# Weights loaded and split in three parts, a separate order for the first batch with scores ahead of values, and an early output projection in the tail

**Trace summary.** One profiled execution on the slowest core, in us unless ns is written; L12 is line 12 of the kernel. 1 busy time (PEld: TensorE's weight loads), 2 busy tenths in 40 slices (PEclk: granted clock), 3 DMA queues, 4 the chain that ended last, 5 costly groups with the idle time before them and its releaser, 6 DMA issues.

```text
span 2623.5 us, 67560 instructions
## 1 busy us (share of the span) xinstructions
PE 2572.5 (98%) x20352; PEld 2359.4 (90%) x20352; DVE 2139.7 (82%) x5329; ACT 1855.7 (71%) x4454; POOL 2060.9 (79%) x2503
## 2 busy tenths in 40 slices
PE   5999999999999999999999999999999999999996
PEld 4999999999999999999999999999999999999995
DVE  5888878888888888788888888887888888888885
ACT  4777677776777776777767777777776677777774
POOL 5787778877778887788777788877887787888774
PEclk9999999999999999999999999999999999999999
DMA  3001000001001010000010010100000100001100
GB/s 146 29 18 32 28 28 24 18 30 32 24 24 32 16 32 28 28 24 20 28 32 24 24 32 16 32 28 28 24 22 26 32 25 26 29 16 32 28 20 9
DMA packets 57247, 75.19 MB, mean 29 GB/s; under 512 B 4992, under 2 KB 39296, under 8 KB 57216
## 3 DMA queue, kind: packets, MB, share of 16 engines
q1 hardware_dynamic: 57216, 74.81, 9.2%
HBM read 66.40 MB, written 8.39 MB: 29 GB/s over the span
## 4 chain that ended last, share of the span: by engine, by line
PE 96%; DVE 1%; DMA 0%; issue 0%; ACT 0%; POOL 0%; SPq 0%; POOLq 0%; DVEq 0%; ACTq 0%
PE ps_work L614 34%; PE ps_o L734 19%; PE ps_pt L719 18%; PE ps_work L707 15%; PE ps_work L668 8%; PE ps_work L677 1%; PE ps_work L647 1%; DMA probs<-wv_t_dram 0%; DVE probs L1166 0%; PE ps_work L673 0%; DVE pt_lo L1177 0%; SPq L347 0%; ACT probs L897 0%; POOL probs L488 0%; DVE kv_out L1097 0%
## 5 line engine op out<-in xcount | busy, mean ns | idle before, releaser
L488 POOL TENSOR_SCALAR probs<-probs,recips 128x512 f32<-128x512 f32 x1024 | 711.8, 707 | 191.5 <-DVE recips L1173 191.2
L1177 DVE TENSOR_TENSOR pt_lo<-ps_pt,pt_hi 128x512 fp32r<-128x512 f32 x1024 | 671.7, 682 | 163.1 <-ACT pt_hi L904 158.7
L897 ACT ACTIVATE probs<-probs,neg_max 128x512 f32<-128x512 f32 x1024 | 734.5, 722 | 64.3 <-DVE neg_max L1166 62.4
L904 ACT CAST pt_hi<-ps_pt 128x512 fp32r<-128x512 f32 x1024 | 560.0, 591 | 298.6 <-PE ps_pt L719 287.4
L1166 DVE CUSTOM_DVE_ANT_1 probs<-ps_work,mask_sb 128x512 f32<-128x512 f32 x960 | 618.6, 683 | 71.0 <-PE ps_work L707 67.9
L719 PE MATMUL ps_pt<-ident,probs 128*128 128x128 f32 x4096 | 557.2, 275 | 6.8 <-POOL probs L488 3.4
L734 PE MATMUL ps_o<-pt_hi,v_hl 128*128 128x256 f32 x2048 | 536.9, 295 | 1.1 <-DVE pt_lo L1177 1.1
L719 PEld LDWEIGHTS ps_pt<-ident,probs 128*128 128x128 f32 x4096 | 455.8, 141 | 74.5 <-issue 52.8
L734 PE MATMUL ps_o<-pt_lo,v_hl 128*128 128x256 f32 x2048 | 507.9, 281 | 0.0
L734 PEld LDWEIGHTS ps_o<-pt_hi,v_hl 128*128 128x128 f32 x2048 | 386.5, 189 | 36.4 <-issue 34.7
L734 PEld LDWEIGHTS ps_o<-pt_lo,v_hl 128*128 128x128 f32 x2048 | 388.5, 190 | 0.0
(11 more groups left out here) (105 smaller groups left out, 5935.1 us busy)
## 6 DMA issues: line engine op xcount, KB each, us to landing
mask_sb<-mask_dram SPq DMA_DIRECT2D x128, 256.0 KB, 3.5
x_sb<-x_dram SPq DMA_DIRECT2D x32, 256.0 KB, 2.7
side_raw<-side_t_dram SPq DMA_DIRECT2D x32, 256.0 KB, 3.9
scr_b<-ctx_t_dram SPq DMA_DIRECT2D x32, 256.0 KB, 2.7
out_dram<-y SPq DMA_DIRECT2D x32, 256.0 KB, 2.1
probs<-wq_t_dram SPq DMA_DIRECT2D x1, 1024.0 KB, 5.1
o_t<-wk_t_dram SPq DMA_DIRECT2D x1, 1024.0 KB, 7.3
wo_sb<-wgk_t_dram SPq DMA_DIRECT2D x1, 1024.0 KB, 9.3
```

The lines of the kernel that those rows point to most:

```text
L488: nc.gpsimd.tensor_scalar(p, p, recips[:, h % RING, t:t + 1], 1.0, ALU.mult, ALU.mult).then_inc(norm_done, 1)
L897: nc.scalar.activation(p, p, ACT.Exp, bias=neg_max[:, h % RING, t:t + 1], scale=-1.0, accum_out=sums[:, h % RING, t:t + 1]).then_inc(exp_d ...
L904: nc.scalar.copy(pt_hi[:, h % 2, 2 * k:2 * k + 2, :], ps_pt[:, k, :, :]).then_inc(pthi_done, 1)
L1177: V.tensor_tensor(pt_lo[:, h % 2, 2 * k:2 * k + 2, :], ps_pt[:, k, :, :], pt_hi[:, h % 2, 2 * k:2 * k + 2, :].bitcast(F32), ALU.subtract). ...
```

**Timings so far.**

| what | value |
|---|---|
| time, median of 3 runs | 2624.91 us (2624.47 to 2627.22) |
| the profiled execution's own time | 2625.27 us |
| its span | 2623.5 us |
| TensorE matmuls busy | 2572.5 us (98%), 20352 instructions |
| VectorE busy | 2139.7 us (82%) |
| ScalarE busy | 1855.7 us (71%) |
| GpSimd busy | 2060.9 us (79%) |
| mean granted TensorE clock | 0.996 of full |

**Reference program.**

```
x = x + xattn(layernorm(x), side, mask, ctx)
#   k = [side @ Wk.T + bk, ctx @ Wgk.T + bgk]; v = [side @ Wv.T + bv, ctx @ Wgv.T + bgv]
#   q = z @ Wq.T + bq;  att = q k.T / 8, -inf where masked;  att = softmax(att)
#   returns (att @ v, heads side by side) @ Wo.T + bo
x = x + ffn(layernorm(x))
#   xq = (x_bf16 / s_in) as e4m3; kq = (kernel / s_k) as e4m3
#   returns (xq @ kq) * (s_in * s_k) + bias
```

**Patch.** The five weights are loaded in three column parts each: heads 0 to 3, heads 4 to 7, heads 8 to 15. Each part has its own semaphores and its own place in a buffer that is not yet in use, and is split by itself. The biases of queries and keys have a semaphore of their own. The prologue makes `zt`, `q`, `k0`, `k1`, then the first scores, then `v1` and `v0`. The first batch has its own instruction order on the four compute engines, in which the second and third parts of the weights are split. For the last batch, the output projection of pairs 0 to 4 is put among the last heads, of pairs 5 and 6 behind the products of head 15, and of pair 7 last. In the tail, VectorE takes the scaling, the bias and the residual sum that GpSimd did, and each half of the last batch's output is stored by itself.

```diff
-PROLOGUE = [("zt_next", 0), ("q", 0), ("k0", 0), ("v0", 0), ("k1", 0), ("v1", 0)]
+PROLOGUE = [("zt_next", 0), ("k0", 0), ("q", 0), ("k1", 0), ("v0", 0), ("v1", 0)]
 WO = ("wo0_prev", "wo1_prev")
 PREV = WO + ("xq_prev", "ff_prev")
 K_KINDS = ("k0", "k1")
@@ -92,10 +92,13 @@
     ("q", 0): 2, ("k0", 0): 0, ("v0", 0): 1, ("k1", 0): 2, ("v1", 0): 0,
 }
 KV_TURN = {chunk: i % KV_RING for i, chunk in enumerate(chunk for chunk in CHUNKS if chunk[0] in KV)}
-TAIL = [(kind, 0) for kind in PREV]
+TAIL = [("xq_prev", 0), ("ff_prev", 0)]
+TAIL_BANK = (0, 2)
 FIRST = [chunk for chunk in CHUNKS if chunk[0] not in PREV]
 LAST = [chunk for chunk in CHUNKS if chunk[0] in PREV or chunk[1] > 0]
-assert [chunk for chunk in CHUNKS if chunk[0] in KV][-4:] == PROLOGUE[2:]
+KV_PROLOGUE = [chunk for chunk in PROLOGUE if chunk[0] in KV]
...
+    def turn(self, chunk):
+        return KV_PROLOGUE.index(chunk) if self.chunks is PROLOGUE else KV_TURN[chunk]
...
+        w_loaded = {n: [sem(f"w_loaded_{n}{part}") for part in range(3)] for n in names}
+        w_hi_done = {n: [sem(f"w_hi_done_{n}{part}") for part in range(3)] for n in names}
+        w_split = {n: [sem(f"w_split_{n}{part}") for part in range(3)] for n in names}
...
+        W_COLS = [slice(0, GW), slice(GW, 2 * GW), slice(2 * GW, H * DK)]
+        probs_flat = probs[:].rearrange("p a b c -> p (a b c)")
+        o_t_flat, wo_flat, y_flat = (w[:].rearrange("p a b -> p (a b)") for w in (o_t, wo_sb, y))
+        W_STAGE = {
+            ("q", 0): (probs_flat, 0),
+            ("k", 0): (probs_flat, 1),
+            ("gk", 0): (probs_flat, 2),
+            ("v", 0): (o_t_flat, 0),
+            ("gv", 0): (o_t_flat, 1),
+            ("k", 1): (wo_flat, 0),
+            ("gk", 1): (wo_flat, 1),
+            ("q", 1): (wo_flat, 2),
+            ("v", 1): (wo_flat, 3),
+            ("gv", 1): (y_flat, 0),
+            ("q", 2): (o_t_flat, 2),
+            ("k", 2): (wo_flat, 0),
+            ("gk", 2): (wo_flat, 2),
+            ("v", 2): (o_t_flat, 0),
+            ("gv", 2): (wo_flat, 0),
+        }
+        def stage(n, part):
+            flat, at = W_STAGE[n, part]
+            width = W_COLS[part].stop - W_COLS[part].start
+            return flat[:, at * DT * GW:at * DT * GW + DT * width].rearrange("p (t n) -> p t n", t=DT)
+        W_NEEDED = {"q": ["q"], "k0": ["k", "gk"], "k1": ["k", "gk"], "v0": ["v"], "v1": ["gv"]}
...
-            load_weight("q")
             load_side(0)
-            load_weight("k")
-            load_weight("gk")
+            load_weight("k", 0)
+            load_weight("gk", 0)
             load_ctx(0)
-            load_const(qk_bias[:, 0, :], bq)
-            load_const(qk_bias[:, 1, :], bk)
-            load_const(qk_bias[:, 2, :], bgk)
-            load_const(s_in_col, row(s_in, 1))
-            load_const(s_k_col, row(s_k, 1))
-            load_const(v_bias[:, 0, :], row(bv, H * DK))
-            load_const(v_bias[:, 1, :], row(bgv, H * DK))
+            load_weight("q", 0)
+            load_const(qk_bias[:, 0, :], bq, biases_loaded)
+            load_const(qk_bias[:, 1, :], bk, biases_loaded)
+            load_const(qk_bias[:, 2, :], bgk, biases_loaded)
+            load_const(s_in_col, row(s_in, 1), biases_loaded)
+            load_const(s_k_col, row(s_k, 1), biases_loaded)
             load_mask(0, 0)
-            load_const(bo_rows[:], row(bo, D))
-            load_const(fb_rows[:], row(ffn_bias, D))
-            load_const(xq[:].rearrange("p (t n) -> p t n", t=DT), ffn_w.rearrange("(t p) n -> p t n", p=P))
+            load_weight("v", 0)
+            load_weight("gv", 0)
+            load_const(v_bias[:, 0, :], row(bv, H * DK), v_bias_loaded)
+            load_const(v_bias[:, 1, :], row(bgv, H * DK), v_bias_loaded)
+            load_weight("k", 1)
+            load_weight("gk", 1)
+            load_weight("q", 1)
+            load_weight("q", 2)
+            load_weight("v", 1)
+            load_weight("gv", 1)
             load_mask(0, 1)
-            load_weight("v")
-            load_weight("gv")
-            sp.wait_ge(w_split, names.index("gk") + 1)
+            load_const(bo_rows[:], row(bo, D), rows_loaded)
+            load_const(fb_rows[:], row(ffn_bias, D), rows_loaded)
+            load_const(xq[:].rearrange("p (t n) -> p t n", t=DT), ffn_w.rearrange("(t p) n -> p t n", p=P), rows_loaded)
+            weight_split("k", 1)
+            weight_split("gk", 1)
+            load_weight("k", 2)
+            weight_split("q", 1)
+            weight_split("v", 1)
+            load_weight("gk", 2)
+            weight_split("v", 0)
+            weight_split("gv", 0)
+            load_weight("v", 2)
+            weight_split("k", 2)
+            load_weight("gv", 2)
+            weight_split("gk", 2)
+            weight_split("gv", 2)
             sp.dma_start(wo_sb[:], wo_t.rearrange("(t p) n -> p t n", p=P)).then_inc(wo_loaded, 16)
...
-            store(B - 1)
-            sp.wait_ge(out_stored, 16 * B)
+            for t in range(QT):
+                wait_apart(sp, "sp", out_done, B + t)
+                sp.dma_start(out[B - 1, t * P:(t + 1) * P, :], y[:, t, :]).then_inc(out_stored, 16)
+            sp.wait_ge(out_stored, 16 * (B + 1))
...
+            p, f = Batch(-1, PROLOGUE), Batch(0, FIRST)
             rstd_of(1, mv_x, var_x, rstd_x, 1)
-            c = Batch(-1, PROLOGUE)
-            split_rows(c, 0)
-            split_rows(c, 1)
-            pool.wait_ge(consts_done, 1)
-            for kind, n in PROLOGUE[2:]:
-                kv_hi_of(c, kind, n)
-                kv_lo_of(c, kind, n)
-            norm(c, H, 0)
-            norm(c, H, 1)
+            split_rows(p, 0)
+            split_rows(p, 1)
+            kv_hi_of(p, "k0", 0)
+            kv_lo_of(p, "k0", 0)
+            kv_hi_of(p, "k1", 0)
+            kv_lo_of(p, "k1", 0)
+            norm(p, H, 0)
+            norm(p, H, 1)
+            kv_hi_of(p, "v0", 0)
+            kv_hi_of(p, "v1", 0)
+            kv_lo_of(p, "v0", 0)
+            kv_lo_of(p, "v1", 0)
+            norm(f, 1, 0)
+            norm(f, 1, 1)
...
-            c = Batch(B, TAIL)
-            rstd_of_y(c)
-            scale_quant_in(c)
-            add_ffn_bias(c)
-            finish(c)
+            rstd_of_y(Batch(B, TAIL))
...
+                if chunk_is_first(c, n):
+                    for w in W_NEEDED.get(kind, []):
+                        pe.wait_ge(w_split[w][min(n, 2)], 1)
...
+            def last_attended(c, t, pairs):
+                if not c.last:
+                    return
+                bank = TAIL_BANK[t]
+                pe.wait_ge(o_done, c.head(2 * pairs[-1] + 2))
+                if pairs[0] == 0:
+                    pe.wait_ge(min_done, 2 * c.head(H))
+                    pe.wait_ge(chunk_free[bank], Batch(B, TAIL).earlier(ALL_KINDS, bank))
+                tile = slice(t * P, (t + 1) * P)
+                for p in pairs:
+                    last = mm(ps_work[:, bank, 0:D], o_t[:, p, tile], wo_sb[:, p, :],
+                              start=(p == 0), stop=(p == H // 2 - 1))
+                if pairs[-1] == H // 2 - 1:
+                    last.then_inc(last_full, 1)
...
-            c = Batch(-1, PROLOGUE)
+            p, f = Batch(-1, PROLOGUE), Batch(0, FIRST)
             pe.wait_ge(ident_done, 1)
-            for kind, n in PROLOGUE:
-                if kind != "zt_next":
-                    pe.wait_ge(w_split, {"q": 1, "k0": 3, "k1": 3, "v0": 4, "v1": 5}[kind])
-                chunk(c, kind, n)
-            pe.wait_ge(consts_done, 1)
-            scores(c, H, 0, PROLOGUE[-1:] * 2)
-            scores(c, H, 1, PROLOGUE[-1:] * 2)
-            pe.wait_ge(wo_loaded, 16)
+            chunk(p, "zt_next", 0)
+            chunk(p, "q", 0)
+            chunk(p, "k0", 0)
+            chunk(p, "k1", 0)
+            scores(p, H, 0, after=(("k1", 0), ("k1", 0)))
+            scores(p, H, 1, after=(("k1", 0), ("k1", 0)))
+            chunk(p, "v1", 0, after=(H, 0))
+            chunk(p, "v0", 0, after=(H, 0))
+            scores(f, 2, 0, after=(None, None))
+            scores(f, 2, 1, after=(None, None))
+            transposes(f, 0, 0)
+            transposes(f, 0, 1)
+            chunk(f, "k0", 1, after=(2, 0))
+            chunk(f, "q", 1, after=(2, 1))
+            chunk(f, "k1", 1, after=(2, 1))
+            transposes(f, 1, 0)
+            transposes(f, 1, 1)
+            outputs(f, 0)
...
                 chunk(c, "k1", 0, after=(14, 1))
+                last_attended(c, 0, range(0, 5))
                 outputs(c, 12)
                 scores(c, 16, 0, after=(("k0", 0), ("v0", 0)))
                 scores(c, 16, 1, after=(("k1", 0), ("v1", 3)))
                 transposes(c, 14, 0)
                 transposes(c, 14, 1)
+                last_attended(c, 1, range(0, 5))
                 outputs(c, 13)
...
             batch(Batch(B - 1, LAST))
             c = Batch(B, TAIL)
             outputs(c, -1)
-            for kind in PREV:
-                chunk(c, kind, 0)
```

(236 more changed lines are left out.)

337 lines of the change are left out of this document (258 added, 79 removed).

**Effect.** The edit saved 0.71% of the run time.

| what | before | after |
|---|---|---|
| time, median of 6 runs each | 2627.19 us | 2607.72 us (2606.36 to 2608.41) |
| span of the profiled execution | 2623.5 us | 2606.0 us |
| TensorE busy | 2572.5 us | 2571.1 us |
| VectorE busy | 2139.7 us | 2147.9 us |

The ratio of after to before is 0.9929, with a 95% interval of 0.9917 to 0.9941: 0.7% faster. The medians differ by 19.5 us and the two profiled spans by 17.5 us; what follows splits the 17.5 us, since only they can be laid side by side.

A forecast was written before the change was run, and what follows sets the result against it. TensorE bounds the kernel, so time can come only from its idle time at both ends and slow-clock matmuls at the start. Sum: 2624.9 - 8.5 (head) - 4 (tail) - 1.5 (bias, scaling) = 2610.9 us; predicted 2611, range 2602 to 2620 us.

The forecast's parts named there:

- The first scores: Head: first scores near 25 us instead of 38.3 us, 13 us earlier, limited by GpSimd's splits of context and keys.
- The reason given for it: Head: first scores need only x, both context halves, a third of three weights and small biases; values go behind scores.
- Value chunks moved behind the scores: Head, counted against the gain: two value chunks, about 3 us of TensorE, move behind the first scores.
- A stall of 2 us by the splits on VectorE: Head: six of fifteen weight parts split behind the first scores, with VectorE already 83% busy; 2 us lost.
- the strongest way to the other side: First batch becomes VectorE-bound, TensorE loses some 18 us, giving 2628 us; slower by over 0.2% had chance 0.04.
- The head's sum: Start of the kernel: earlier first scores less moved value chunks and VectorE stall, a gain of 8 to 9 us.
- The tail: End of the kernel: earlier output projections gain 4 us; bias adds, scaling on VectorE and fewer hand-overs give 1.5 us.
- Taking the output projection out of the end: Tail: five of eight head pairs earlier, two overlapping the last head's sum; about 1 us exposed, 6 us removed.
- The early matmuls: Tail: early projections put 4.6 us where TensorE idles about a third; 2 us counted back.
- Bias, scaling and store: Tail: bias adds and scaling on VectorE, with fewer hand-overs, give 1.5 us.

**Why the forecast of the time held, and which of its reasons did not.**

**What bounds the kernel.** The forecast was 2611 us (2602 to 2620 us), and 2607.7 us was measured. The gain was forecast as 14.0 us, counted from 2624.9 us, the median of three runs; six runs of the kernel before gave 2627.19 us, and the gain was 19.5 us by the medians and 17.5 us by the profiled spans. So the gain was forecast 3.5 us too small against the spans and 5.5 us against the medians; that the time missed by only 3.3 us is luck in part, as the kernel before took 2.3 us longer in six runs than in the three that the forecast started from. The forecast said that TensorE bounds the kernel, and that time can only come from its idle time at the two ends. That held. From 60 us to the last 43.5 us TensorE idles about 1 us in 2500, with or without the change; the span fell from 2623.5 to 2606.0 us, 10.35 us of it ahead of a mark in the last batch (the same six matmuls of scores start at 2567.28 and 2556.93 us) and 7.15 us behind it.

**The main cause.** The larger part, the head, comes mostly from what the first scores waited for, and not from the pieces in which the weights come. Before, the value weights were the last loads in the queue, issued at 12.4 us and taken up by ScalarE at 25.4 us, and the query bias waited for all ten constants (ScalarE waited 8.5 us for it). The two waits of ScalarE in the trace before (idle time in brackets, with what ended it):

```profile
22.53 0.84 ACT L862 ACTIVATE q_hi<-ps_work,qk_bias 128x256 fp32r<-128x256 f32 x2 [8.50 <-DVE scales L1220]
...
25.42 1.91 ACT L916 ACTIVATE wv_hi<-probs 128x2048 fp32r<-128x2048 f32 x1 [2.05 <-DMA probs<-wv_t_dram]
```

With the kernel before changed in nothing but the order of its loads and three semaphores for the constants, the mark came 5.99 us earlier. With the changed kernel's prologue (scores ahead of values, the query's parts and the last value weight split earlier), weights still whole and the loop's order in the first batch, it came another 2.93 us earlier (and in the changed kernel, scores put behind the values again cost 2.8 us). The first batch's own order gave 0.12 us and the three parts 1.31 us; both are no larger than what executions of one kernel differ by (0.8 to 3.7 us). The four steps sum to the 10.35 us. How the 5.99 us divide between the loads' order and the constants' semaphores was not tried. By the two lines above the value weights ended the last wait, but ScalarE had come free from the constants only 2.05 us before; my estimate from that is that earlier value weights alone could have brought some 2 us, and that the rest needed the constants' own semaphores as well.

**The first scores, forecast near 25 us, 13 us earlier.** They came at 21.95 us, 16.35 us earlier. This is the term that was mis-sized most. The forecast had the limit at GpSimd's splits of context and keys; the chain of the changed kernel goes instead through ScalarE, which stands at a weight part of heads 4 to 7 that lands at 17.5 us before it copies the keys at 18.64 us, and only then through GpSimd's splits of these keys (0.63 and 1.59 us).

**The reason given for it.** The forecast said that the first scores need only x, both context halves, a third of three weights and the small biases. The third is a quarter, as the first part holds 4 of 16 heads, and it was the item that mattered least: with whole weights in a good order the kernel took 2608.56 us against 2607.72 us, with a profiled span 1.3 us longer. Order was worth far more. With whole weights in two poorer orders the span was 14.9 and 9.7 us longer than after the change, once because one low part stood behind two weight splits (TensorE waited 13.8 us for it), once because the last weight's split stood behind four exponentials (a wait of 5.3 us, and the matmuls behind it at half the rate). Taking those two as evidence for the parts would have been a mistake; the run in the good order, which removed their visible waits, decided it.

**Value chunks moved behind the scores, forecast 3 us.** They took 4.56 us there, as TensorE ran at half rate again (granted clock 0.50 from 26.00 to 29.45 us), about the 4.65 us that they had taken ahead of the scores. Of the 16.35 us that the scores came earlier, 10.07 us were idle time saved and 6.28 us busy time: these 4.65 us, and 1.6 us by which the matmuls of keys ran faster, which was lost again behind the first scores. Up to the mark TensorE was busy 2537.68 us before and 2537.57 us after, so only the idle time was gain.

**A stall of 2 us by the splits on VectorE.** Too high. TensorE idled 4.6 us between the first scores and 120 us, about as before (4.9 us up to 80 us and none to 120 us), and with 4.3 us of VectorE's late split work taken away (low parts of four weights left out) the mark came only 0.57 us earlier (1.4 us by the medians). The chain of waits from 31 to 53 us lies on VectorE nearly throughout, and VectorE is busy 9.9 of every 10 us from 40 to 60 us, yet taking 4.3 us from it wins no more than 0.6 to 1.4 us. So the strongest way to the other side that the forecast named, a first batch bound by VectorE, did not come about.

**The head's sum, 8 to 9 us,** came out at 10.35 us because the three terms missed partly against each other: 3.35 us too little for the scores, 3.28 us too little for the busy time that moved behind them, and 2.26 us too much for the stall (idle time behind the first scores fell by 0.26 us where 2 us more were forecast). From the 8 us that its terms gave, that leads to 10.33 us; that two of the errors cancelled was luck.

**The tail, forecast 4 us and 1.5 us.** Taking the output projection out of the end was put at 6 us and measured 6.77 us (8.94 to 2.17 us), also in part by luck: about 1 us was to stay exposed and 2.17 us did, but 1.5 us of gaps around the two old projections (7.44 us of matmuls in 8.94 us) went too. The early matmuls were to cost 2 us of their 4.6 us and cost 1.26 us of 4.32 us. Bias, scaling and store gave 1.64 us. With the tail alone changed, the span fell by 7.0 us; with the head alone, by 10.5 us.

**What to carry to other kernels.**

When a kernel is bound by one engine for nearly all its time, count the idle time of that engine at both ends: it is all there is to win, and a first result that comes 16 us earlier is worth only the idle time in it. In a prologue, look first at what stands last in the load queue and at semaphores that count loads of unequal urgency; here that was worth 6 us with a few lines, and the splitting of loads about 1 us. An experiment that undoes a part of a tuned order needs an order of its own: look in its trace for a wait that it made itself, before its time is taken as the price of the part.

**What the runs showed of the hardware.**

TensorE's rate at the start does not follow the column of the granted clock. In the kernel after, that column says 1.00 for the first 20 us, but a matmul of 128x256 takes 0.41 us up to 15.8 us and 0.28 us from then on:

```profile
15.38 0.41 PE L742 MATMUL ps_work<-kv_hi,wk_hi 128*128 128x256 f32 x1
15.59 0.41 PE L742 MATMUL ps_work<-kv_hi,wk_lo 128*128 128x256 f32 x1
15.80 0.32 PE L742 MATMUL ps_work<-kv_lo,wk_hi 128*128 128x256 f32 x1
15.97 0.27 PE L742 MATMUL ps_work<-kv_hi,wgk_hi 128*128 128x256 f32 x1
```

Two stretches of the same trace (the last three numbers are the granted clock, DMA's share and GB/s):

```profile
12.00:15.80 3.80, 3.76 (x17) 3.79 (x18) 0.63 (x2) 0.82 (x2) 0.00 (x0) 1.00 1.01 357
...
26.00:29.45 3.45, 3.15 (x14) 3.15 (x15) 2.43 (x10) 2.77 (x7) 0.73 (x2) 0.50 0.00 0
```

It started the 0.41 us matmuls at 12.04 us, after nearly 3 us without work. After waits of 3.3 us and 2.0 us the same product took 0.41 us again until 29.45 us, and there the column shows it: 0.50, the lower of the two levels, 1.2 GHz. The Trainium skill, in "TensorE: Matmul & The Clock Gate", section "Part 1: The HAM clock gate", says that "the default state is throttled, and activity releases the throttle"; the 0.41 us at the start agree with it, and the column's 1.00 there does not.

An operation of VectorE with two tensors in SBUF waits while GpSimd subtracts one such tensor from another. With the low part of one late weight cut to 4 elements per row, it still took 1.20 us and ended with GpSimd's subtraction beside it:

```profile
48.92 1.30 POOL L542 TENSOR_TENSOR k_lo<-kv_out,k_hi 128x512 fp32r<-128x512 f32 x1
...
49.05 1.20 DVE L1554 SCALAR_TENSOR_TENSOR wgv_lo<-wo_sb,wgv_hi 128x4 fp32r<-128x4 f32 x1
```

A second such cut started at 39.70 us, took 0.39 us and also ended with a subtraction (38.77 to 40.06 us). The other two, at 38.00 and 50.78 us, took 0.15 us each; beside them GpSimd ran operations with a single tensor. The Trainium skill, "GPSIMD Engine Reference", section "1. Specifications", has GpSimd's SBUF interfaces shared with VectorE, with contention for operations of VectorE with two SBUF inputs; this trace agrees. In the changed kernel it makes the difference between 2.30 us and 1.21 us for a split of 1024 elements per row:

```profile
22.96 1.59 POOL L542 TENSOR_TENSOR k_lo<-kv_out,k_hi 128x512 fp32r<-128x512 f32 x1
...
23.34 2.30 DVE L1548 SCALAR_TENSOR_TENSOR wq_lo<-o_t,wq_hi 128x1024 fp32r<-128x1024 f32 x1
...
37.42 1.21 DVE L1548 SCALAR_TENSOR_TENSOR wk_lo<-wo_sb,wk_hi 128x1024 fp32r<-128x1024 f32 x1
...
37.50 1.61 POOL L536 TENSOR_SCALAR k_hi<-kv_out 128x512 fp32r<-128x512 f32 x1
```

The first shares 1.21 us with a subtraction, and the 1.09 us that are left are about what the second takes.
